# Softplus passes of a selective scan moved from VectorE to GpSimd and ScalarE

**Profiler page.** How to read it: one execution, slowest core, us unless ns; L and a number is a source line. 1 busy time by engine, 2 the same in 40 slices (tenths; PEclk the granted TensorE clock), 3 DMA queues, 4 the chain that set the end, 5 groups by cost and what they waited for, 6 DMA issues and landing times. The chain is left out here.

```text
span 24171.0 us, 265157 instructions
## 1 busy us (share of the span) xinstructions
PE 18292.5 (76%) x76616; PEld 9520.5 (39%) x76616; DVE 20943.5 (87%) x23970; ACT 10983.1 (45%) x21369; POOL 12364.5 (51%) x8381
## 2 busy tenths in 40 slices
PE   4999999989777777767777776777767677777777
PEld 2666666655433333323333332333333233332345
DVE  6777777756899999989999998999999899999966
ACT  1333333321255555555555554555555455555533
POOL 1121211121066666666666666666666666666632
PEclk9999999999888887878888887878888788888889
DMA  4100101056622222234343433222222333434367
GB/s 108 29 25 25 29 25 29 23 170 179 161 63 69 61 71 69 63 69 81 72 82 72 84 72 82 75 84 76 83 87 73 80 74 78 79 74 83 72 180 209
DMA packets 1862621, 1945.97 MB, mean 81 GB/s; under 512 B 1378876, under 2 KB 1700478, under 8 KB 1811072
## 3 DMA queue, kind: packets, MB, share of 16 engines
q1 hardware_dynamic: 1836800, 1819.19, 31.4%
q0 software_dynamic: 24576, 113.27, 1.2%
HBM read 1412.67 MB, written 519.64 MB: 80 GB/s over the span
## 5 line engine op out<-in xcount | busy, mean ns | idle before, releaser
L1778 POOL TENSOR_TENSOR prod<-state,cb 128x1152 f32<-128x1152 f32 x3072 | 7768.1, 2529 | 5424.2 <-DVE state L1852 5294.1
L1584 PE MATMUL ybank<-prod,ident 128*128 128x384 f32 x18432 | 8674.7, 620 | 609.4 <-DVE yt L1863 599.8
L1852 DVE TENSOR_TENSOR_SCAN state<-decay,carry,drive_b 128x1154 f32<-128x1154 f32 x3072 | 8031.1, 2614 | 237.9 <-DVE drive_b L1836 202.6
L1584 PEld LDWEIGHTS ybank<-prod,ident 128*128 128x128 f32 x18432 | 4223.1, 240 | 3150.2 <-issue 1835.2
L1663 ACT ACTIVATE decay<-delta,a_neg 128x384 f32<-128x384 f32 x9216 | 4963.1, 602 | 23.2 <-POOL delta L1752 13.7
L1836 DVE TENSOR_TENSOR drive_b<-du,bbank 128x1155 f32<-128x1155 f32 x3072 | 4198.9, 1367 | 511.3 <-issue 112.0
L1575 PE MATMUL bbank<-bc,sel 96*128 96x384 bf16 x3072 | 1149.2, 374 | 3978.9 <-DVE drive_b L1836 3973.5
L1673 ACT ACTIVATE du<-carry 128x2 f32<-128x2 f32 x3072 | 632.9, 206 | 6995.7 <-DVE drive_b L1836 6995.7
L1575 PEld LDWEIGHTS bbank<-bc,sel 96*128 96x128 bf16 x3072 | 299.3, 97 | 6282.0 <-DVE drive_b L1836 5818.8
L343 POOL TENSOR_TENSOR a_centred<-a_xin,a_mean 96x3072 f32<-96x3072 f32 x48 | 322.8, 6724 | 3461.9 <-DMA a_xin<-x 3461.9
L1552 PE MATMUL pbank<-u,xpw 128*56 128x384 f32 x2304 | 1296.0, 708 | 128.1 <-DMA u<-xc 125.9
(11 more groups left out here) (160 smaller groups left out, 24855.2 us busy)
## 6 DMA issues: line engine op xcount, KB each, us to landing
cb<-c_rows SPq DMA_DIRECT2D x768, 768.0 KB, 7.7
u<-xc SPq DMA_DIRECT2D x96, 2304.0 KB, 19.1
ysum<-yt SPq DMA_DIRECT2D x96, 2304.0 KB, 10.8
yt<-ysum SPq DMA_DIRECT2D x72, 2304.0 KB, 21.4
c_rows<-xf SPq DMA_DIRECT2D x144, 480.0 KB, 12.9
s_xt<-x SPq DMA_DIRECT2D x12, 4608.0 KB, 29.3
a_xin<-x SPq DMA_DIRECT2D x48, 1152.0 KB, 7.2
x<-a_xin SPq DMA_DIRECT2D x48, 1152.0 KB, 5.6
```

The lines of the kernel that those rows point to most:

```text
L1584: mm = pe.matmul(ybank[:, j, 0:LINE], ident[:, :], prod[n % 4][:, j, :], start=n == 0, stop=n == N - 1)
L1778: pool.tensor_tensor(prod[n % 4][:, :, :], state[n % 4][:, :, 0:LINE], cb[q % 2][:, n:n + 1, :].broadcast_to([128, NJ, LINE]), ALU.mult).t ...
L1852: sc = dve.tensor_tensor_scan(out=h, data0=a, data1=d, initial=carry[:, n, first:first + 1], op0=ALU.mult, op1=ALU.add)
```

**Timings so far.**

| what | value |
|---|---|
| median of 3 runs | 24,140.09 us (24,138.06 to 24,178.97) |
| the profiled execution: its own time, its span | 24,172.66 us, 24,171.0 us |
| busy: PE, DVE, ACT, POOL | 76%, 87%, 45%, 51% |
| window 7,000 to 20,000 us: busy PE, DVE, ACT, POOL | 9,198, 12,208, 6,920, 8,630 us of 13,000 |
| granted TensorE clock in that window | 0.81 |
| scans (L1852) in 6,600 to 7,000 and in 23,000 to 23,300 us | 74 and 24 of 3,072; none before or after |

**Reference program.**

```python
dts, Bsx, Csx = jnp.split(jnp.einsum('bkdl,kcd->bkcl', xs, x_proj_w), [R, R + N], axis=2)   # R = 12, N = 8
delta = softplus(jnp.einsum('bkrl,kdr->bkdl', dts, dt_projs_w) + bias)
def step(h, inp):                      # along the 192*192 pixels of an image
    d, ut, bt, ct = inp
    h = jnp.exp(d[..., None] * A) * h + (d * ut)[..., None] * bt[:, :, None, :]
    y = jnp.einsum('bkdn,bkn->bkd', h, ct)
    return (h, y)
# y + D * u of the four directions is summed
```

**Change tried.** The three softplus passes `soft_low`, `soft_log` and `soft_sum` go from VectorE to GpSimd. Their scalar constants are added by two more ScalarE passes (`Identity` with a bias). The carry copies go from GpSimd to ScalarE. The row projection's three pairs of matmuls are issued at states 0, 1 and 2, ahead of that state's sums, in place of all at state 2 behind them. The y addition is made in three pieces, before scan 2, after scan 2 and before scan 3, each with its own count of `y_done`. The scan also waits for `prod_done`, which the carry copies implied before.

```diff
 # TensorE: x_proj takes j; its waits and its semaphore stand at j == 0 and j == NJ - 1
 def add_up(it, q, n):
     pe.wait_ge(prod_done, at(it, q) * N + n + 5)
-    if n == 0:
-        pe.wait_ge(y_done, at(it, q) + 1)
     for j in range(NJ):
+        if n == 0:
+            pe.wait_ge(y_done, at(it, q) * NJ + j + 1)
 ...
+    if two and n < NJ:
+        x_proj(*two, n)
     if n >= 2:
         add_up(it, q, n - 2)
     elif before:
         add_up(*before, n + N - 2)
-    if two and n == 2:
-        x_proj(*two)
 # ScalarE
     act.activation(tail[:, :, :], low[:, :, :], ACT.Square, scale=C2 ** 0.5,
-                   bias=consts[:, 1:2]).then_inc(quad_ready, 1)
+                   bias=consts[:, 1:2]).then_inc(quad_done, 1)
+    act.wait_ge(quad_done, at(it, q) + 1)
+    act.activation(tail[:, :, :], tail[:, :, :], ACT.Identity,
+                   bias=consts[:, 2:3]).then_inc(quad_ready, 1)
 ...
+def soft_full(it, q):
+    act.wait_ge(soft_ready, 2 * at(it, q) + 2)
+    act.activation(high[:, :, :], high[:, :, :], ACT.Identity,
+                   bias=ln_one[:, 1:2]).then_inc(high_full, 1)
+def carry_out(it, q, n):
+    act.wait_ge(scan_done, at(it, q) * N + n + 5)
+    act.activation(carry[:, n, :], state[n % 4][:, :, edge], ACT.Copy).then_inc(carry_done, 1)
 ...
         decays(it, q, n + 2)
     elif one:
         decays(*one, n + 2 - N)
+    if n >= 2:
+        carry_out(it, q, n - 2)
+    elif before:
+        carry_out(*before, n + N - 2)
     if one and n == 0:
         soft_high(*one)
+        soft_ln(*one)
     if one and n == 1:
         soft_quad(*one)
     if one and n == 2:
-        soft_ln(*one)
+        soft_full(*one)
 # GpSimd
+def soft_low(it, q):
+    pool.wait_ge(soft_ready, 2 * s + 1)
+    ...
+    pool.tensor_scalar(low[:, :, :], tail[:, :, :], SPLIT, None, ALU.min).then_inc(low_ready, 1)
+def soft_log(it, q):
+    pool.wait_ge(quad_ready, at(it, q) + 1)
+    pool.tensor_tensor(low[:, :, :], tail[:, :, :], low[:, :, :], ALU.mult).then_inc(log_low, 1)
+def soft_sum(it, q):
+    pool.wait_ge(high_full, s + 1)
+    pool.wait_ge(log_low, s + 1)
+    pool.tensor_tensor(low[:, :, :], high[:, :, :], low[:, :, :], ALU.add).then_inc(log_ready, 1)
 ...
+    if one:
+        soft_low(*one)
     for n in range(N):
         ...
-        pool.tensor_copy(carry[:, n, :], state[n % 4][:, :, edge]).then_inc(carry_done, 1)
+        if one and n == 1:
+            soft_log(*one)
         if one and n == 3:
+            soft_sum(*one)
+        if one and n == 4:
             deltas(*one)
-        if one and n == 4:
+        if one and n == 5:
             delta_u(*one)
 # VectorE: soft_low, soft_log (scalar_tensor_tensor) and soft_sum (scalar_tensor_tensor) are gone
 def scan(it, q, n):
     ...
     dve.wait_ge(carry_done, g + START)
+    dve.wait_ge(prod_done, g + 1)
 ...
         drive_in(it, q, n)
         if before and n == TAKE:
-            take_y(*before)
-        if one and n == 0:
-            soft_low(*one)
-        if one and n == 3:
-            soft_log(*one)
-            soft_sum(*one)
+            take_y(*before, 0)
+        if before and n == TAKE + 1:
+            take_y(*before, 2)
         ...
         scan(it, q, n)
+        if before and n == TAKE:
+            take_y(*before, 1)
```

More of the change, by code:

```diff
@@ L1313, in scan_phase @@
         ln_one = sb("ln_one", [128, 2])
-        consts = sb("consts", [128, 2])
+        consts = sb("consts", [128, 3])
         relu = sb("relu", [128, NJ, LINE])
@@ L1394, in _ @@
                 dve.memset(consts[:, 1:2], C1 / (2 * C2 ** 0.5))
+                dve.memset(consts[:, 2:3], C0 - C1 * C1 / (4 * C2))
                 dve.memset(ln_one[:, :], 1.0).then_inc(w_one, 1)
@@ L1430, in scan_phase @@
         sp_waited = sem("sp_waited")
+        pool_waited = sem("pool_waited")
         u_in = [sem(f"u_in{i}") for i in range(2)]
@@ L1443, in scan_phase @@
             sem, ("drive_done", "scan_done", "prod_done", "carry_done", "acc_done", "y_done"))
-        start_done = sem("start_done")
+        start_done, quad_done, high_full = map(sem, ("start_done", "quad_done", "high_full"))
         def direction(block, turn, k):
@@ L1514, in chunk_end @@
                     here = sp.snap(chunk(2 * it + i)) if not last else chunk(2 * it + i)
-                    wait(y_done, at(it, (i + 1) * SUBS) + 1)
+                    wait(y_done, (at(it, (i + 1) * SUBS) + 1) * NJ)
                     sp.dma_start(part(ysum, here), yt[i][:, :, :, :]).then_inc(y_out[i], 16)
@@ L1543, in _, with x_proj @@
             def _(pe):
-                def x_proj(it, q):
+                def x_proj(it, q, j):
                     s = at(it, q)
-                    if q % SUBS == 0:
+                    if j == 0 and q % SUBS == 0:
                         pe.wait_ge(u_in[q // SUBS % 2], tiles(it + 1))
-                    if later(s):
+                    if j == 0 and later(s):
                         pe.wait_ge(dt_taken, s * NJ)
[L1551 to L1555, removed]
+                    mm = pe.matmul(pbank[0:XR, 0:LINE], xpw[:, k, j, :],
+                                   lines(u[q // SUBS % 2], j, col, first_line(q)),
+                                   start=j == 0, stop=j == NJ - 1)
+                    if j == NJ - 1:
+                        mm.then_inc(xp_done, 1)
                 def step_size(it, q, j):
@@ L1586, in add_up @@
                     mm.then_inc(acc_done, 1)
-                x_proj(0, 0)
+                for j in range(NJ):
+                    x_proj(0, 0, j)
                 for j in range(NJ):
@@ L1591, in _ @@
                 spread_b(0, 0, 0)
-                x_proj(0, 1)
+                for j in range(NJ):
+                    x_proj(0, 1, j)
                 for j in range(NJ):
@@ L1651, in soft_quad @@
                     act.activation(tail[:, :, :], low[:, :, :], ACT.Square, scale=C2 ** 0.5,
-                                   bias=consts[:, 1:2]).then_inc(quad_ready, 1)
+                                   bias=consts[:, 1:2]).then_inc(quad_done, 1)
+                    act.wait_ge(quad_done, at(it, q) + 1)
+                    act.activation(tail[:, :, :], tail[:, :, :], ACT.Identity,
+                                   bias=consts[:, 2:3]).then_inc(quad_ready, 1)
                 def soft_ln(it, q):
+                    act.wait_ge(high_ready, at(it, q) + 1)
                     act.activation(high[:, :, :], high[:, :, :], ACT.Ln, scale=1.0 / (1.0 + SPLIT),
                                    bias=1.0).then_inc(soft_ready, 1)
+                def soft_full(it, q):
+                    act.wait_ge(soft_ready, 2 * at(it, q) + 2)
+                    act.activation(high[:, :, :], high[:, :, :], ACT.Identity,
+                                   bias=ln_one[:, 1:2]).then_inc(high_full, 1)
                 def decays(it, q, n):
@@ L1674, in starts @@
                                    ACT.Copy).then_inc(start_done, 1)
+                edge = 0 if rev else LINE - 1
+                def carry_out(it, q, n):
+                    act.wait_ge(scan_done, at(it, q) * N + n + 5)
+                    act.activation(carry[:, n, :], state[n % 4][:, :, edge], ACT.Copy).then_inc(carry_done, 1)
                 def start_sums(it, q, j):
@@ L1693, in _ @@
                 soft_high(0, 0)
+                soft_ln(0, 0)
                 soft_quad(0, 0)
-                soft_ln(0, 0)
+                soft_full(0, 0)
                 front(0, 1)
@@ L1734, in _ @@
                 pairs(act, step)
+                for n in range(N - 2, N):
+                    carry_out(NPAIR - 1, QS - 1, n)
             @block.gpsimd
@@ L1747, in _ @@
                 pool.memset(carry[:, :, :], 0.0).then_inc(ready, 1)
+                def soft_low(it, q):
+                    s = at(it, q)
+                    pool.wait_ge(soft_ready, 2 * s + 1)
+                    if later(s):
+                        pool.wait_ge(delta_ready, s)
+                    pool.sem_inc(pool_waited, 1)
+                    pool.tensor_scalar(low[:, :, :], tail[:, :, :], SPLIT, None, ALU.min).then_inc(low_ready, 1)
[3 more added lines that the diff above has]
+                def soft_sum(it, q):
+                    s = at(it, q)
+                    pool.wait_ge(high_full, s + 1)
+                    pool.wait_ge(log_low, s + 1)
+                    pool.tensor_tensor(low[:, :, :], high[:, :, :], low[:, :, :], ALU.add).then_inc(log_ready, 1)
                 def deltas(it, q):
@@ L1764, in delta_u @@
                     m.then_inc(du_ready, 1)
+                soft_low(0, 0)
+                soft_log(0, 0)
+                soft_sum(0, 0)
                 deltas(0, 0)
                 delta_u(0, 0)
-                edge = 0 if rev else LINE - 1
                 def step(it, q, last, before):
                     one = ahead(it, q, 1, last)
+                    if one:
+                        soft_low(*one)
                     for n in range(N):
@@ L1791, in _ @@
                 if turn == 0:
```

(21 more changed lines are left out.)

**Predicted.** The prediction took VectorE to set the pace of the scan stage: 24,140 us less 2,180 for the passes removed, plus 270 given back, makes 22,230 us, with a range of 21,750 to 22,900 us.

**Outcome.** Change in run time: -5.9%.

The changed kernel takes 22,720.08 us (median of 4 runs, 22,712.34 to 22,735.66) against 24,139.08 us before: 1,419 us less, a ratio of 0.9409 with a 95% interval of 0.9393 to 0.9426. The profiled execution has a span of 22,710.6 us.

A forecast was written before the change was run, and what follows sets the result against it.

The forecast's parts named there:

- The main cause: Scan stage: taking softplus minimum, product and sum off VectorE, which sets the pace, saves 5.68 us a step, 2,180 us.
- the work fits on GpSimd: Scan stage: GpSimd, with three passes more and carry copies gone, has about 34 us of work against some 37 a step.
- The way to the other side: TensorE held at its lower clock through the scan stage: some 45 us a step, about 24,900 us; chance of slower 0.07.
- the charge: Scan stage: 0.7 us a step given back for a late y addition and GpSimd lagging, some 270 us.
- an earlier projection shortens VectorE's wait for the first subtraction: Scan stage: the earlier row projection should also shorten VectorE's wait for the split of B; no size given.

**Why the prediction was right in direction and range, and too high in its gain.**

The main cause of the measured outcome is the one forecast. VectorE sets the pace of the scan stage, and the change takes the softplus minimum, product and sum off it: 2,151 us of its time in the trace, where 2,180 us were forecast. With these passes and the carry copies moved alone the kernel took 23,180 us against 24,166 us, 986 us less. The row projection split over three states and the y addition made in three pieces bring the rest. Without them VectorE waits 345 us for the matmul that spreads B over the partitions, which then stands behind the whole projection in TensorE's queue. Made alone these two gave 362 us, but in another way (below), and they were not separated from each other.

That the work fits on GpSimd was right. In the window from 15,000 to 16,000 us its passes sum to 902 us in 26.4 steps (211 scans), 34.2 us a step where about 34 us were forecast, against 37.9 us that a step takes. The minimum was dearer there than assumed (3.1 in place of 2.5 us). With one operand of a small VectorE subtraction read from PSUM and a ScalarE copy for it issued earlier (below), the kernel ran at 22,161 us with the same GpSimd passes, so in the changed kernel they did not set the pace.

The way to the other side, TensorE held at its lower clock through the stage, did not occur: the granted clock from 7,000 to 20,000 us rose from 0.81 to 0.86, and the mean matmul of the sums over the states went from 620 to 593 ns.

The step that failed is the charge, "0.7 us a step" or 270 us for a late y addition and a lagging GpSimd. The measured give-back is about 730 us (2,151 - 1,419), and its place was another. VectorE's idle time ahead of the y addition grew by 43 us only. The largest part is one small instruction that the change did not touch, the second subtraction in splitting B, which makes the last of B's three bfloat16 parts: its own time grew by 112 us and the idle time ahead of it by 448 us, together 560 us. It reads two operands from SBUF, and GpSimd, now busy 34.2 of 37.9 us a step, is in a pass that reads SBUF when the subtraction's turn comes: in 376 of 384 steps, and in each of these the subtraction ends 0.41 to 0.42 us after GpSimd's product. In the other eight it takes 0.55 us. The prediction had no term for this; that 22,720 us still lies in its range is owed to the width of the range.

That GpSimd's pass holds it, that is, keeps it from finishing until the pass is over, is shown by four kernels. The idle time of 479 us ahead of it is a wait for a ScalarE copy, which stands behind copies that wait for GpSimd. With that copy issued earlier, the wait fell to 30 us and the kernel did not become measurably faster (22,704 us); the subtraction took 2,419 in place of 1,286 ns and still ended 0.41 us after GpSimd's product. With its second operand read from PSUM on top of that it took 548 ns and the kernel 22,161 us, a gain of 2,017 us against 1,419. With the operand in PSUM but the copy left late, it took 549 ns, the wait stayed at 477 us and the gain was 1,703 us: the wait is a loss of its own, but one that shows only where the hold is gone. These two kernels read zeros from PSUM in place of B's second part, and so leave the subtraction of that part out. With nothing left out, and the subtraction moved to behind the scan of state 7, where it can start before GpSimd's product, it took 860 ns and the kernel 22,324 us.

The Trainium skill says this on the page "SBUF — State Buffer", section "Who interferes with whom": a VectorE instruction with two SBUF inputs contends with a GpSimd instruction that reads SBUF, and the order of issue decides which of the two is blocked. The traces agree, with the 2,419 and 548 ns above; in the kernel with the moved subtraction it started 0.05 us ahead of the product and the product took 2.85 in place of 2.49 us.

A second part of the give-back is 184 us of idle time ahead of the scans. A scan waits for its own drive where nothing stands between the two. There are 1,402 such waits in place of 1,058, since the removed passes stood in some of these places, and each takes 0.27 in place of 0.19 us on the mean, which is the larger part of the growth. The change makes the scan also wait for an earlier product of GpSimd. The six kernels with that added wait have the longer gap and the two without it the shorter one, but no kernel takes it out alone, so this cause is not shown.

Two smaller points failed. The forecast that an earlier projection shortens VectorE's wait for the first subtraction did not come true: the idle time ahead of it went from 87 to 132 us, and 120 us of that are six long waits, of up to 25.4 us, not one a step. And part of what was removed had been a hold as well. The softplus product took 2,450 ns where the sum of the same shape took 1,418 ns, since GpSimd's product ran beside it. Splitting the projection and y without moving any pass brought it to 1,584 ns, and that alone is worth 333 us, where that kernel gained 362 us.

What stays open is how the three moved passes would share 986 us among them; they were not moved one by one.

**What to carry to other kernels.**

Before work goes from VectorE to GpSimd, list the VectorE instructions that stay and read two operands from SBUF, and ask what GpSimd will be doing at their turn. A hold shows as a longer instruction, not as a wait, so compare mean durations of the same form in different places; if an instruction grows when the wait ahead of it goes, the wait alone was not the cause. Two things ended or shortened the hold here: an operand in PSUM (tried with zeros, so what it costs to have the right values there is not shown), and a place right behind an instruction that GpSimd waits for.

**What the runs showed of the hardware.**

In the changed kernel a GpSimd pass over 1152 elements a partition with one operand took longer than one with two: the minimum (tensor_scalar, float32) 3,117 ns, products and sum (tensor_tensor) 2,494 to 2,634 ns.

VectorE's scan, which reads the decay from SBUF and the drive from PSUM, took 2,614 to 2,617 ns on the mean in every kernel, with GpSimd's passes running beside it. The subtraction of 32 x 384 elements took 0.55 us free and 2.42 us on the mean where it started early in a product of GpSimd. A small GpSimd instruction was stretched the other way round: the carry copy of three elements a partition took 1.32 us beside a VectorE pass with two SBUF operands, 0.19 us elsewhere.
